# Rows of scores spread with the scores as the stationary operand, and new orders around the loop, in a two-layer graph network

### Which function is being tuned?

```python
# layer 0
y = x @ w;  s = y @ a
A = s[:, None] + s[None, :]
A = tanh(A / 8) * 8;  A = where(A >= 0, A, 0.1 * A);  A = exp(A) * adj
A = A / A.sum(-1, keepdims=True) * adj.sum(-1, keepdims=True)
x = layernorm(x + A @ x @ w)
# layer 1
Xw = x @ Wv + bv;  sj = Xw @ aw[:256];  si = Xw @ aw[256:]
alpha = adj * exp(leaky_relu(sj[None, :] + si[:, None] + ab, 0.2))
t = alpha / (alpha.sum(-1, keepdims=True) + 1e-12)
H = x @ Wk[0] + t @ x @ Wk[1] + t @ t @ x @ Wk[2] + biases
out = layernorm(x + relu(H))
```

### What does the change do?

How the row is formed, and the lists of steps.

The product of ones and diagonal becomes a product whose stationary operand is the column of scores, read 128 times over with stride zero, and whose moving operand is the identity. The steps of ScalarE that built diagonals, their buffers and their semaphores are gone. The lists ahead of and behind the loop are reordered on all five engines; the loop's own lists are the same, and its bounds are written in another way with the same values. In the drain, `turn` also waits for the products that read the same slot four graphs earlier.

```diff
             def turn(g):

                 done(sp, low_ready, g)
+                for weighed in (weighed2, weighed1, weighed0):
+                    first(sp, weighed, g, -SLOTS)
...
             def spread_s0(g, bank_sem, ahead=0):
-                pe.wait_ge(diagonal0_ready, g.number + 1)
-                freed(pe, g, bank_sem, ahead)
-                for t in range(T):
-                    last = nc.tensor.matmul(s0_banks[g.number][:, t:N:T], ones[:, :], diagonal0[:, g.number, t, :],
+                done(pe, s0_ready, g)
+                freed(pe, g, bank_sem, ahead)
+                for t in range(T):
+                    last = nc.tensor.matmul(s0_banks[g.number][:, t:N:T], scores[:, g.slot, 2, t:t + 1].to_broadcast([P, P]), identity32[:, :],
                                             start=True, stop=True)
...
             stay_warm(17)
...
-            straight(((embed, 0, None), (embed, 1, None), (spread_s0, 0, None), (embed, 2, y_kept, -2),
-                      (spread_s0, 1, None), (weigh_v, 0, None), (embed, 3, y_kept, -2), (attend0, 0),
-                      (turn_top, 0, tanh0, 0), (spread_s0, 2, None), (attend0, 1), (spread_top, 0, top_scaled, 0),
-                      (embed, 4, h_ready, -4), (spread_s0, 3, v_kept, -3), (attend0, 2), (embed, 5),
-                      (turn_first, 0, tanh0, 2), (attend0, 3), (need_W10, None), (weights0, 0, tanh0, 1),
-                      (turn_first, 1, XT_kept, -1), (need_W2, None), (weights2, 0, h_ready, 1), (embed, 6),
-                      (weights1, 0, XT_kept, 1), (weights2, 1, G_kept, -1), (spread_s1, 0, up_ready, 0),
-                      (weights1, 1), (attend0, 4), (weights2, 2, G_kept, -1), (weights1, 2), (spread_s1, 1, z1, -1),
-                      (hop1, 0), (embed, 7), (hop2, 0, tanh0, 3), (weights2, 3), (attend0, 5), (need_w_parts, None)))
+            straight(((embed, 0, None), (embed, 1, None), (spread_s0, 0, None), (weigh_v, 0, None),
+                      (spread_s0, 1, None), (embed, 2, y_kept, -2), (embed, 3, y_kept, -2), (spread_s0, 2, None),
+                      (attend0, 0), (turn_top, 0, tanh0, 0), (attend0, 1), (embed, 4, h_ready, -4),
+                      (spread_s0, 3, v_kept, -3), (spread_top, 0, top_scaled, 0), (attend0, 2), (embed, 5),
+                      (turn_first, 0, tanh0, 2), (attend0, 3), (turn_first, 1, XT_kept, -1), (need_W10, None),
+                      (weights0, 0, tanh0, 1), (need_W2, None), (weights2, 0, h_ready, 1), (embed, 6),
+                      (spread_s1, 0, up_ready, 0), (weights1, 0, XT_kept, 1), (weights2, 1, G_kept, -1), (attend0, 4),
+                      (weights2, 2, G_kept, -1), (spread_s1, 1, z1, -1), (weights1, 1), (hop1, 0), (weights1, 2),
+                      (embed, 7), (hop2, 0, tanh0, 3), (weights2, 3), (attend0, 5), (need_w_parts, None)))
...
-            def make_diagonal(target, column, ready):
-                act.wait_ge(id_step, 8)
-                for t in range(T):
-                    last = nc.scalar.activation(target[:, t, :], identity32[:, :], ACT.Copy, scale=column[:, t:t + 1])
-                last.then_inc(ready, 1)
...
-            straight(((sum_adj, 0), (diagonal_s0, 0), (keep_y, 0), (diagonal_s0, 1), (tanh_first, 0), (keep_y, 1),
-                      (keep_y, 2), (tanh_first, 1), (exp_0, 0), (sum_adj, 1), (high_w, None), (exp_0, 1),
...
+            straight(((keep_y, 0), (sum_adj, 0), (tanh_first, 0), (keep_y, 1), (tanh_first, 1), (exp_0, 0),
+                      (keep_y, 2), (exp_0, 1), (tanh_first, 2), (keep_y, 3), (sum_adj, 1), (high_w, None), (exp_0, 2),
...
-            straight(((bias_products, None), (s0_column, 0), (s0_column, 1), (s0_column, 2), (leaky0, 0), (leaky0, 1),
-                      (keep_v, None), (largest_entries, None), (s0_column, 3), (residual0, 0), (top_of_all, None),
...
+            straight(((s0_column, 0), (bias_products, None), (s0_column, 1), (keep_v, None), (leaky0, 0), (leaky0, 1),
+                      (s0_column, 2), (largest_entries, None), (s0_column, 3), (leaky0, 2), (residual0, 0),
...
```

More of the change, by code:

```diff
@@ L22 @@
 FIRST = 8
+FULL = 8
 TURNED = 2
@@ L34, in graph_layers_kernel @@
     C = D // P
-    assert N == D == 2 * P and K == 3 and (B - RING) % RING == 0
-    BLOCKS = (B - RING) // RING
+    assert N == D == 2 * P and K == 3 and B % RING == FIRST % RING == 0
     pair_row = nc.dram_tensor("pair_row", [B, 2, N], F32, kind="Internal").ap()
@@ L88, in graph_layers_kernel @@
                         (W[:, 0], 0, 2 * D + 2, 3 * D + 2))
-        diagonal0 = sb("diagonal0", [P, 4, T, P])
-        diagonal1 = sb("diagonal1", [P, 6, T, P])
         xT_in = sb("xT_in", [P, SLOTS, C, N])
@@ L188, in graph_layers_kernel @@
         negated0, negated1 = sem("negated0"), sem("negated1")
-        diagonal0_ready, row0_spread = sem("diagonal0_ready"), sem("row0_spread")
-        diagonal1_ready, row1_spread = sem("diagonal1_ready"), sem("row1_spread")
+        row0_spread, row1_spread = sem("row0_spread"), sem("row1_spread")
         block = ctx.enter_context(nc.Block())
@@ L229, in steady @@
         def steady(eng, steps):
-            with eng.Fori(1, BLOCKS + 1) as q:
+            with eng.Fori(FIRST // RING, B // RING) as q:
                 for u in range(RING):
                     for step, back in steps:
-                        step(Graph(q, u + FIRST - RING, back))
+                        step(Graph(q, u, back))
         def straight(steps, base=0):
@@ L327, in _ @@
                       (next_x, 2), (next_rows, 3), (next_adj, 3), (next_x, 3), (next_xT, 4), (next_xT, 5),
-                      (next_rows, 4), (next_rows, 5), (next_x, 4), (next_xT, 6), (next_adj, 4), (next_rows, 6),
-                      (next_xT, 7), (send_s0, 4), (next_x, 5)))
+                      (next_rows, 4), (next_x, 4), (next_xT, 6), (next_rows, 5), (send_s0, 4), (next_rows, 6),
+                      (next_x, 5), (next_xT, 7), (next_adj, 4)))
             steady(sp, ((next_rows, 1), (spread_pair, 4), (turn, 6), (send_pair, 3), (next_xT, 0), (next_x, 2),
                         (next_adj, 3)))
[L332 to L335, removed]
+            straight(((spread_pair, -4), (send_pair, -3), (next_x, -2), (turn, -6), (next_adj, -3), (spread_pair, -3),
+                      (next_x, -1), (turn, -5), (send_pair, -2), (spread_pair, -2), (next_adj, -2), (next_rows, -1),
+                      (send_pair, -1), (turn, -4), (next_adj, -1), (spread_pair, -1), (turn, -3), (turn, -2),
+                      (turn, -1), (store_halves, -1)), B)
         @block.tensor
@@ L339, in embed @@
             def embed(g, bank_sem=h_ready, ahead=-3):
-                if isinstance(g.number, int):
+                full = isinstance(g.number, int) and g.number < FULL
+                if full:
                     landed(pe, xT_landed, g)
                 else:
-                    done(pe, xT_low_ready, g, -FIRST)
+                    done(pe, xT_low_ready, g, -FULL)
                 freed(pe, g, bank_sem, ahead)
                 bank = embed_bank(g)
-                if isinstance(g.number, int):
+                if full:
                     for t in range(T):
@@ L458, in spread_s1 @@
             def spread_s1(g, bank_sem, ahead=0):
-                n = s1_index[g.number]
-                pe.wait_ge(diagonal1_ready, n + 1)
+                done(pe, s1_ready, g)
                 freed(pe, g, bank_sem, ahead)
                 for t in range(T):
-                    last = nc.tensor.matmul(s1_banks[g.number][:, t:N:T], ones[:, :], diagonal1[:, n, t, :],
+                    last = nc.tensor.matmul(s1_banks[g.number][:, t:N:T], scores[:, g.slot, 1, t:t + 1].to_broadcast([P, P]), identity32[:, :],
                                             start=True, stop=True)
@@ L520, in _ @@
             steady(pe, ((weights1, 5), (hop1, 7), (weights0, 7), (embed, 0), (hop2, 7), (weights2, 4), (attend0, 2)))
-            straight(((weights0, -7), (hop1, -7), (weights0, -6), (weights1, -5), (weights2, -4),
-                      (attend0, -2, h_ready, -1), (weights0, -5), (hop2, -7), (hop1, -6), (weights0, -4),
-                      (weights1, -4), (attend0, -1, h_ready, -1), (spread_s1, -4, z1, -27), (weights2, -3),
+            straight(((hop1, -7), (weights1, -5), (weights0, -7), (hop2, -7), (weights2, -4), (weights0, -6),
+                      (attend0, -2, h_ready, -1), (weights0, -5), (weights1, -4), (hop1, -6),
+                      (spread_s1, -4, z1, -27), (weights0, -4), (attend0, -1, h_ready, -1), (weights2, -3),
@@ L674, in high_W10 @@
                 high_parts(weight_parts[2:], Wh10_ready)
-            straight(((sum_adj, 0), (diagonal_s0, 0), (keep_y, 0), (diagonal_s0, 1), (tanh_first, 0), (keep_y, 1),
-                      (keep_y, 2), (tanh_first, 1), (exp_0, 0), (sum_adj, 1), (high_w, None), (exp_0, 1),
[L678 to L684, removed]
+            straight(((keep_y, 0), (sum_adj, 0), (tanh_first, 0), (keep_y, 1), (tanh_first, 1), (exp_0, 0),
```

(60 more changed lines are left out.)

### What did one profiled run look like?

One profiled execution on the slowest core, in us unless ns is written; L12 is line 12 of the kernel. 1 busy time (PEld: TensorE's weight loads), 2 busy tenths in 40 slices (PEclk: granted clock), 3 DMA queues, 4 the chain that ended last, 5 costly groups with the idle time before them and its releaser, 6 DMA issues.

```text
span 372.8 us, 8072 instructions
## 1 busy us (share of the span) xinstructions
PE 358.3 (96%) x2377; PEld 315.7 (85%) x2377; DVE 304.4 (82%) x893; ACT 276.8 (74%) x628; POOL 214.6 (58%) x363
## 2 busy tenths in 40 slices
PE   8987998999999999999999999999999999999992
PEld 8866877888888888888888888888888888888881
DVE  1488358888889988889889988889889988878785
ACT  1878947878778678788778687887868777777462
POOL 1245516677666577676646676766656664544533
PEclk9999999999999999999999999999999999999997
DMA  7993294666656756567565556766555645312022
GB/s 197 386 340 67 48 228 114 195 192 194 195 169 161 187 120 178 179 193 197 193 173 139 151 140 194 200 190 188 178 171 155 152 142 114 59 29 58 28 77 94
DMA packets 68581, 59.32 MB, mean 159 GB/s; under 512 B 42832, under 2 KB 44496, under 8 KB 68560
## 3 DMA queue, kind: packets, MB, share of 16 engines
q1 hardware_dynamic: 62320, 49.36, 48.5%
q10 hardware_dynamic: 6240, 9.71, 7.3%
HBM read 42.73 MB, written 8.45 MB: 137 GB/s over the span
## 4 chain that ended last, share of the span: by engine, by line
PE 86%; DMA 3%; DVE 3%; ACT 3%; SPq 1%; POOL 1%; issue 1%; ACTq 0%; POOLq 0%
PE p L381 21%; PE pX L426 15%; PE pU L436 14%; PE pY L371 13%; PE pX L381 11%; PE pY L358 9%; DMA ab_all<-in_ab 2%; DMA pair_all<-pair_row 2%; PE pY L350 1%; SPq L266 1%; ACT E L555 1%; ACT Wh L665 1%; ACT X L563 1%; PE pX L371 1%; DVE top L813 1%
## 5 line engine op out<-in xcount | busy, mean ns | idle before, releaser
L381 PE MATMUL p<-Wh,XT 128*128 128x256 f16 x512 | 93.9, 272 | 0.0
L770 POOL TENSOR_TENSOR E<-E,adj_in 128x512 f32<-128x512 f32 x32 | 41.3, 1290 | 67.2 <-ACT E L569 67.2
L381 PE MATMUL p<-Wl,XT 128*128 128x256 f16 x256 | 69.5, 271 | 0.0
L371 PE MATMUL pY<-y,E 128*128 128x257 f32 x248 | 59.6, 382 | 2.4 <-ACT y L633 1.8
L426 PE MATMUL pX<-G,E 128*128 128x257 f32 x256 | 61.0, 381 | 0.0
L436 PE MATMUL pU<-U,E 128*128 128x256 f32 x248 | 58.6, 379 | 0.0
L645 ACT ACTIVATE res<-H,shift,rstd 128x256 f32<-128x256 f32 x62 | 33.8, 592 | 32.4 <-POOL shift L730 32.4
L774 POOL TENSOR_TENSOR E<-E,adj_in 128x512 f32<-128x512 f32 x32 | 46.0, 1439 | 19.7 <-ACT E L596 19.7
L381 PEld LDWEIGHTS p<-Wh,XT 128*128 128x128 f16 x512 | 49.5, 97 | 7.1 <-issue 0.2
L371 PEld LDWEIGHTS pY<-y,E 128*128 128x128 f32 x248 | 46.2, 196 | 7.9 <-POOL E L770 2.6
L426 PEld LDWEIGHTS pX<-G,E 128*128 128x128 f32 x256 | 48.0, 196 | 4.5
(11 more groups left out here) (126 smaller groups left out, 768.3 us busy)
## 6 DMA issues: line engine op xcount, KB each, us to landing
xT_in<-in_xT SPq DMA_DIRECT2D x32, 256.0 KB, 5.8
adj_rows<-in_adj SPq DMA_DIRECT2D x32, 256.0 KB, 6.4
adj_in<-in_adjT SPq DMA_DIRECT2D x32, 256.0 KB, 6.2
x_in<-in_x SPq DMA_DIRECT2D x32, 256.0 KB, 6.0
result<-res ACTq DMA_DIRECT2D x31, 256.0 KB, 2.8
pair_all<-pair_row SPq DMA_DIRECT2D x28, 256.0 KB, 4.9
W<-in_Wk ACTq DMA_DIRECT2D x1, 768.0 KB, 12.3
XT<-X SPq DMA_TRANSPOSE x30, 2.8
```

The source lines that it names most:

```text
L371: last = nc.tensor.matmul(bank[:, t, 0:D + 1], E0[:, g.slot, j, t:N:T], y[:, g.slot, j, :], start=(j == 0), stop=(j == T - 1))
L381: last = nc.tensor.matmul(bank[:, t, 0:hi - lo], XT[:, g.slot, xp, t, c, :], wp[:, c, lo:hi], start=(n == 0), stop=(n == 3 * C - 1))
L770: nc.gpsimd.tensor_tensor(E0[:, g.slot], E0[:, g.slot], adj_in[:, g.place], ALU.mult).then_inc(E0_ready, 1)
```

### How long did it take before?

| what | value |
|---|---|
| time, median of 3 runs | 373.18 us (372.35 to 373.21) |
| the profiled execution: its time, and its span | 374.83 us, 372.8 us |
| TensorE (PE) busy | 358.3 us, 96% of the span |
| VectorE (DVE) busy | 304.4 us, 82% |
| ScalarE (ACT) busy | 276.8 us, 74% |
| GpSimd (POOL) busy | 214.6 us, 58% |
| granted TensorE clock, mean | 0.993 |
| share of TensorE in the chain that ended last | 86% |

### What was expected?

TensorE was taken to bound the kernel from about 60 us on, leaving only its idle time in the start: 0.4 + 0.8 + 1.1 = 2.3 us, so 373.2 - 2.3 = 370.9 us, 8 times in 10 between 369.0 and 372.8.

### Did it help?

The kernel now needs 0.93% more time.

The change made the kernel slower: 376.83 us (median of 5 runs, 373.64 to 377.05) against 372.92 us for the kernel before in the same comparison (median of 5). The ratio is 1.0093, with a 95% interval of 1.0052 to 1.0134. One of the five executions took only 373.64 us. The profiled execution after took 377.05 us with a span of 374.9 us, close to its median.

The account below looks back on a forecast made before the run.

Parts of the forecast that it names:

- the two last waits of the start: TensorE's waits of 0.92 and 1.28 us, hanging on transfers, then ScalarE's order; half of their 2.20 us taken, minus 1.1 us.
- The sum: Gains in TensorE's start: 0.4 + 0.8 + 1.1 = 2.3 us, taken from 373.2 us.
- The early gains: In the start: minus 0.4 us at the first spread and minus 0.8 us from the chain starting earlier.
- an earlier chain and a less busy ScalarE: In the start: tanh, leaky, exp and adjacency product begin earlier, ScalarE has 4.7 us less to do; minus 0.8 us.
- The first spread's wait of 0.42 us: TensorE's first large wait in the start goes for certain, the spread following the second embedding at once; minus 0.4 us.
- The work taken off ScalarE: Diagonal steps gone: 20 of 395 ns, 6.9 us in all; of these 12 x 0.395 = 4.7 us in the start.
- What was to be won: TensorE's idle time in the start: four large waits, together 4.37 us, a little under 6 with smaller ones.
- the wait of 1.75 us for the bank of the embedding: In TensorE's start: kept, as the new list has embedding and the product filling its bank side by side; no gain.
- The spread products: TensorE's work stays: each spread is still two groups of small products with the same sizes.
- the drain: Behind the loop: new orders have nothing to win ahead of the last products; given 0.
- The way to the other side: Layer 1's first graphs late into loop, transfer meets crowded queue, 54 us wait grows 3 us or more: 374.5 us; slower 0.08.

### Why was the prediction wrong?

**Direction and main cause.** Faster was forecast, 370.9 us with 74% on faster; measured were 376.83 us against 372.92 us, 0.93% slower. The main cause is at the end of the start, at 55 to 62 us of the execution. The new lists put two steps of graph 4 (the high part on ScalarE, the low part on VectorE) ahead of the two steps that free the bank for graph 5's attention product (the score column and the copy of y of graph 7). TensorE arrived at that product at 54.9 us and waited 2.73 us, and behind the wait its clock was granted at 0.50 (1.2 GHz) from about 59 to 62 us. With the two pairs alone turned in the old kernel, the wait was 2.51 us, the clock fell as well, and it took 375.75 us against 373.01 us (a ratio of 1.0064, 1.0041 to 1.0088). With these two pairs alone put back in the new kernel, the clock stayed at 1.00 and it took 374.46 us, 2.4 us less by the medians. With the wait left and merely filled with 11 products whose result nobody uses, the clock stayed at 1.00 too, and it took 375.31 us, 1.5 us less. The last two differences are within the spread of the new kernel's runs (373.64 to 377.05 us); the traces carry them. From graph 5's product to the end the span is 317.3 us where the clock fell and 315.7 us where the wait was filled, and the product starts 5.23 us behind the return of its row of scores instead of 3.90. So by these traces the two pairs cost 1.3 us by the wait and 1.6 us by the clock.

The Trainium skill, page "TensorE: Matmul & The Clock Gate", section "Part 1: The HAM clock gate", says that the clock has two levels and follows how busy TensorE has recently been; these traces agree, with 0.50 behind waits of 2.73 and 2.51 us, and 1.00 where the 2.73 us were filled.

**What is left, and open.** With the two pairs put back, the kernel still had a ratio of 1.0049 (1.0032 to 1.0066) to the kernel before. The new order of TensorE also puts the spread of graph 0's row ahead of the product that gives graph 1's scores, and the sending of graph 5's row waits for those scores. With that put back too, the ratio was 1.0011, whose interval (0.9993 to 1.0030) holds 1. But the traces do not show the way from this order to the time: the row was sent 0.33 us earlier, its read from DRAM went out at the same time (46.11 and 46.13 us), and it was back 2.0 us earlier only because the read took 4.85 instead of 6.85 us. Whether the order or chance shortened the read stays open.

**The step that failed** is the one on the two last waits of the start, 0.92 and 1.28 us. I took half of them as a gain of 1.1 us, "with the scores sent a little earlier and a shorter list", without following the new lists there. The scores were sent no earlier (42.34 us against 42.29), and on both engines the list was longer ahead of the copy of y. The new lists and the trace before would have shown it: the high part costs ScalarE 0.5 us, the low part VectorE 0.7, and both now stood ahead of what released TensorE in the trace before. The two waits went from 0.92 and 1.28 us to 0.15 and 2.73, from 2.20 us together to 2.88, where a fall to 1.1 was forecast. The sum also had no term for the clock, which put 1.6 us behind the longer wait.

**The early gains** (0.4 us from the first spread, 0.8 us from an earlier chain and a less busy ScalarE) were smaller than taken and did not last. The first spread's wait of 0.42 us was called certain. It was gone, but it was not there either in the trace of the old kernel with the two pairs turned, which still builds the diagonals (no wait, spread at 11.08 us); there the step that needs the small constant ahead of the column of scores started at 10.07 us, and in the trace before at 10.37. TensorE started graph 4's embedding at 21.96 us, after a new wait of 1.32 us for the transfer of its input, and graph 6's at 36.57 us. That is a lead of 0.7 us over the trace before (22.69 and 37.30), and of 0.4 us over that other trace of the old lists (22.39 and 37.01). All of it went into the wait at 57 us. Arriving earlier there only made that wait longer, since graph 5's product hangs on a row that goes through DRAM and on the copy, not on TensorE. With the new operand alone, and 20 steps of 395 ns gone from ScalarE, the kernel took 373.33 us against 373.01 us, no difference. The work taken off ScalarE was also put too high, at 12 x 0.395 = 4.7 us for the start: ScalarE was busy for 6.9 us with all 20 steps, as their records overlap (20 x 0.395 would be 7.9), and 12 of 20 are 4.1 us.

**What was to be won** was overstated too. The trace before was of an execution of 374.83 us, 1.7 us above the median of 373.18 us from which I subtracted. In it, one issue of SyncE ahead of the row's read took 2.75 us. The old lists with the new operand had one wait of 0.55 us there instead of 0.92 and 1.28 us, in an execution 0.75 us below its median. I counted waits of a long execution as if the median had them. An estimate for a typical execution of the kernel before (372.92 us, span 370.9): graph 5's product starts at 370.9 - 315.5 = 55.4 us, where the trace has 57.33. So the new kernel's product looks only 0.3 us late beside that trace (57.62), while by the medians the new kernel is 3.9 us slower.

**The parts that held:** the wait of 1.75 us for the bank of the embedding stayed (1.78). The spread products cost about the same, 274 to 284 ns a record against 274 to 300 in before's groups. And the drain gave nothing: from graph 5's product on, at the full clock, the old and the new lists both take 315.5 to 315.8 us. The way to the other side that I named (a transfer meets a crowded queue, the wait near 54 us grows by 3 us or more, 374.5 us) did not happen: that wait shrank to 0.15 us. The wait behind it grew, by 1.45 us, and by an order on two engines and not by a queue, and I had not thought of the clock.

### What carries over to other kernels?

Where a list of steps is reordered, look up in the new list what stands ahead of each step that released the bottleneck engine in the old trace; that is worth more than counting the work taken off another engine. A wait of TensorE at its full clock can cost twice: here a wait of 2.73 us was followed by half clock that cost 1.6 us more, and filling the gap with products that nobody uses gave those 1.6 us back. Where the bottleneck engine waits for a chain through other engines, measure from the event that starts the chain (here the row's return, 3.9 or 5.2 us before the product) and not by the length of the wait, which also grows when the engine arrives earlier. And set the time of the profiled execution beside the median before counting its waits as something that can be won.

### What did the runs show of the hardware that was not expected?

- The clock fell late. TensorE took up work at 57.62 us at a granted clock of 1.00, which was 0.50 from about 58.9 to 62.3 us, while it was busy all the time. Waits of 1.75 to 1.78 us between 27 and 30 us left it at 1.00 in every trace, and so did one of 2.25 us at 21 us with SyncE's old list of transfers; 2.51 and 2.73 us at 55 us did not.
- The read that spreads graph 5's row of scores from DRAM to all partitions (256 KB written) took 3.71, 4.49, 4.85, 5.35, 5.92, 6.19, 6.34 and 6.85 us in eight traces. In the kernel after the 16 DMA engines moved 22 GB/s from 51.0 to 52.0 us; the cause was not found.
- Between 42 and 52 us, SyncE's issue of a 256 KB load mostly took 0.33 to 0.38 us, but 2.75, 2.71 and 3.59 us once each in three traces (all with SyncE's old list) and 0.94 us once in a fourth, and what stood behind it in the list went out that much later.
- VectorE's step that forms the low part of graph 4 took 0.69 us where no product of GpSimd ran at its start, 0.91 us where it started 0.37 us before one ended, and 1.42 us where it started 0.87 us before. In the last two it ended 0.54 and 0.55 us behind that product.
